# Value and output weights loaded one pair later in the DMA queue that turns the probability planes

## What was changed

After an even unit, SP loads the value and output weights of the pair before, not of its own pair; in pair 2 (i is FIRST) it loads none there, since those of pair 1 are in already. Those of pair 6 are loaded once all units have been turned. Nothing else differs: the waits inside `load_wvo`, its destination and GpSimd's order are the same.

```diff
@@ -358,10 +358,11 @@
                     for z in range(2):
                         turn_plane(n, half, z)
                 i, h = divmod(n, 2)
-                if h == 0:
-                    load_wvo(i)
+                if h == 0 and i > FIRST:
+                    load_wvo(i - 1)
                 elif h == 1 and i + 3 <= LAST:
                     load_wqk(i + 3)
+            load_wvo(LAST - 1)
             sp.wait_ge(qk_ps, LAST)
             sp.dma_start(wqk_sb[:, (LAST - 1) % 2, 0:2 * D], wvo[LAST][:, P:]).then_inc(wo_in, 16)
```

## The computation

```python
# x (2, 128, 256), ctx (2, 2048, 128); 16 heads of 128 in 8 groups that share keys and values
q = (text_hidden @ Wq)          # 16 heads
k = (vision_tokens @ Wk)        # 8 heads, each used by two query heads
v = (vision_tokens @ Wv)
scores = jnp.einsum('bhtd,bhsd->bhts', q, k) / scale
attn = jax.nn.softmax(jnp.where(mask, scores, -jnp.inf), axis=-1)
out = jnp.einsum('bhts,bhsd->bhtd', attn, v)
return out.transpose(...).reshape(B, T_text, 16 * 128) @ Wo
```

## The kernel as it stood

| | |
|---|---|
| median of 3 runs | 175.18 us (174.72 to 181.64) |
| the profiled execution: its time | 174.14 us |
| its span, slowest core (core 3) | 172.3 us (cores 170.3 to 172.3) |
| TensorE products (PE) | busy 157.1 us, 91% |
| VectorE (DVE) | busy 115.0 us, 67% |
| ScalarE (ACT) | busy 107.1 us, 62% |
| GpSimd (POOL) | busy 66.8 us, 39% |
| SP's queue | 71.6% of the DMA engines' time, 26.94 MB |

### Its profile

One profiled execution on the slowest core, in us unless ns is written; L12 is line 12 of the kernel. 1 busy time (PEld: TensorE's weight loads), 2 busy tenths in 40 slices (PEclk: granted clock), 3 DMA queues, 4 the chain that ended last, 5 costly groups with the idle time before them and its releaser, 6 DMA issues.

```text
span 172.3 us, 3163 instructions; the slowest of 8 cores (170.3 to 172.3 us)
## 1 busy us (share of the span) xinstructions
PE 157.1 (91%) x1116; PEld 125.9 (73%) x1116; DVE 115.0 (67%) x364; ACT 107.1 (62%) x174; POOL 66.8 (39%) x78
## 2 busy tenths in 40 slices
PE   5999999989999999599989986895999998999991
PEld 5867888958888768477867855573899897986550
DVE  0599997578597988558879766696242555754641
ACT  2376899763976875667389746946374720775620
POOL 2104992899000078009205900961091351141000
PEclk9999999999999999969999999999699999999999
DMA  5897899999089996999899779919605960000000
GB/s 134 223 309 200 270 308 315 332 221 165 20 160 175 229 209 116 222 178 211 134 202 220 116 177 195 177 27 242 134 2 177 344 211 4 0 0 4 0 4 8
DMA packets 51924, 27.47 MB, mean 159 GB/s; under 512 B 47172, under 2 KB 48196, under 8 KB 51524
## 3 DMA queue, kind: packets, MB, share of 16 engines
q1 hardware_dynamic: 51732, 26.94, 71.6%
q10 hardware_dynamic: 176, 0.33, 0.6%
HBM read 15.69 MB, written 0.03 MB: 91 GB/s over the span
## 4 chain that ended last, share of the span: by engine, by line
PE 33%; issue 28%; POOL 23%; DVE 5%; ACT 4%; DMA 4%; SPq 1%; POOLq 0%; DVEq 0%
POOL wvo_lo L401 6%; POOL yacc L412 5%; POOL wvo_hi L399 4%; PE tr_ps L571 3%; POOL outT_lo L405 3%; POOL planes L439 3%; PE sc_ps L584 2%; DMA pt<-planes 2%; PE sc_ps L550 2%; DMA x_sb<-in_x 2%; PE misc_ps L532 2%; PE sc_ps L554 2%; PE sc_ps L551 2%; PE sc_ps L962 2%; PE sc_ps L848 2%
## 5 line engine op out<-in xcount | busy, mean ns | idle before, releaser
L1263 DVE CUSTOM_DVE_ANT_0 probs<-sc_ps,pen 128x512 f32<-128x512 f32 x63 | 42.0, 685 | 5.3 <-issue 5.2
L1007 ACT ACTIVATE probs<-probs,nmax 128x2048 f32<-128x2048 f32 x16 | 32.2, 2010 | 10.6 <-DVE nmax L1268 10.3
L1282 DVE SCALAR_TENSOR_TENSOR planes<-probs,planes 128x1024 f16<-128x1024 f32 x20 | 27.0, 1348 | 9.3 <-ACT planes L998 6.1
L550 PE MATMUL sc_ps<-ctxT_hi,qk_hi 128*128 128x512 f32 x63 | 29.3, 465 | 0.0
L998 ACT ACTIVATE planes<-probs 128x1024 f16<-128x1024 f32 x20 | 21.0, 1057 | 10.9 <-DMA pt<-planes 10.0
L1274 DVE TENSOR_TENSOR pt<-tr_ps,pt 128x512 fp32r<-128x512 f32 x24 | 16.4, 688 | 15.8 <-ACT pt L986 15.7
L405 POOL TENSOR_TENSOR outT_lo<-outT,outT_hi 128x256 fp32r<-128x256 f32 x7 | 6.2, 880 | 50.6 <-ACT outT_hi L1022 50.6
L554 PE MATMUL sc_ps<-ctxT_hi,qk_lo 128*128 128x512 f32 x63 | 25.2, 400 | 0.2 <-DVE qk_lo L1252 0.2
L551 PE MATMUL sc_ps<-ctxT_lo,qk_hi 128*128 128x512 f32 x63 | 25.1, 399 | 0.0
L986 ACT CAST pt<-tr_ps 128x512 fp32r<-128x512 f32 x24 | 13.7, 591 | 11.6 <-PE tr_ps L571 11.3
L412 POOL TENSOR_TENSOR yacc<-yacc,y_new 128x256 f32<-128x256 f32 x14 | 13.2, 945 | 11.1 <-ACT y_new L1038 10.6
(11 more groups left out here) (268 smaller groups left out, 336.0 us busy)
## 6 DMA issues: line engine op xcount, KB each, us to landing
w_sb<-in_w SPq DMA_DIRECT2D x1, 3072.0 KB, 11.7
w_sb<-in_w SPq DMA_DIRECT2D x1, 2992.0 KB, 20.9
wqk_sb<-in_wqk SPq DMA_DIRECT2D x7, 320.0 KB, 5.1
wvo_sb<-in_wvo SPq DMA_DIRECT2D x7, 320.0 KB, 3.9
win<-in_win_t SPq DMA_DIRECT2D x1, 1288.0 KB, 12.8
ctxT_raw<-in_ctx_t SPq DMA_DIRECT2D x4, 256.0 KB, 7.2
pt<-planes SPq DMA_TRANSPOSE x40, 3.6
wout<-in_wout_t SPq DMA_DIRECT2D x1, 512.0 KB, 8.1
```

The costliest lines, as they stand in the source:

```text
L550: nc.tensor.matmul(score_bank(n, j), qk_hi[:, buf, cols], ctxT_hi[:, js], start=True, stop=False)
L1007: nc.scalar.activation(probs[:, n % 2], probs[:, n % 2], ACT.Exp, bias=nmax[:, n % 2:n % 2 + 1], scale=1.0, accum_out=zsum[:, n:n + 1]).th ...
L1263: nc.vector.tensor_tensor_reduce(probs[:, n % 2, js], score_bank(n, j), pen[:, js], SCALE, -3e38, ALU.add, ALU.max, mx[:, n % 2, j:j + 1]) ...
L1282: nc.vector.scalar_tensor_tensor(out=planes[:, 1, half_of(half)], in0=probs[:, m % 2, half_of(half)], scalar=RAISE, in1=planes[:, 0, half_ ...
```

## Timing with the edit

The changed kernel takes 0.96 of the time of the kernel before, with a 95% interval of 0.950 to 0.970: faster, by 7.0 us of 175. The comparable executions took 168.67 and 167.32 us. Two of the four executions are left out of the ratio, as two cores of a die ran at a lower granted clock in them (0.89 to 0.90); they alone lift the plain median of all four to 172.87. The profiled execution took 168.67 us, its span is 166.9 on core 3, the cores lie between 163.9 and 166.9.

A forecast was written before the change was run, and what follows sets the result against it. SP's queue, its weight loads waiting for GpSimd's splits, was taken as the bound. Queue steps of 8.8 us plus 0.8 to 1.7 for the clock made 9.6 to 10.5; 9.5 off 175.18 gave 165.7, stated as 165.5, range 162.5 to 171.5.

The forecast's parts named there:

- Rival A: SP's queue runs through without the loop's waits for splits: gain 8.8 to 10.5 us, time 164.5 to 166.5; chance 0.62.
- B: The loop of planes or GpSimd-VectorE collisions replace the removed wait, halving the gain: about 5 us, time 170; chance 0.24.
- B's signs: ScalarE's planes at L998 would wait for landings more than the 10 us of the kernel before.
- the collisions: GpSimd's moved splits meeting VectorE's low planes: 1.35 us each, 5.4 at most; nothing new counted in the forecast.
- The wait in the queue: SP's weight load waits for GpSimd's split, holding up odd units' transposes: 22.3 us in five waits, four in the loop.
- The free pace of 13.39: Three later pairs come down to the queue's pace from pair 2 to pair 3, 13.39 us: 5.4 us gained.
- Nothing for pair 2's load: Dropping that load saves SP a 0.57 us issue, but unit 5's first transpose waited for its plane anyway: 0.
- The lower clock, 0.8 to 1.7 us: TensorE's low-clock stretch after unit 13's stall, behind the queue's last step, would disappear: 0.8 to 1.7 us gained.
- TensorE as the next floor: TensorE's own work, 13.5 us a pair, just above the queue's 13.39, would bind by turns with the queue.
- GpSimd beside VectorE: Shared SBUF ports: splits at new places may delay VectorE's low planes; nothing counted, but gain could be as low as 4.1.
- The slack of the later load, 1.8 us: In pair 4 GpSimd's split of the later-landing weights ends 1.8 us before `low_outT` is due: hidden, likewise in later pairs.
- Rival D: Late weights make GpSimd's split hold up `low_outT` and TensorE in four pairs: 7 us slower, 182; chance 0.05.

## Afterwards

### Why the prediction was right, and where its sum was off

The mechanism held: forecast 165.5 us with a range of 162.5 to 171.5; 0.96 of 175.18 is 168.2. The gain is 7.0 where 9.5 was forecast, and the ratio's interval gives 5.3 to 8.7, so 9.5 lies above it. Rival A's own range, 164.5 to 166.5, was missed as well: the time fell between A and B (170), though B's signs are absent, as ScalarE's waits for landings fell, from 10.0 to 6.8 us on core 3, and the collisions did not come. Point by point, from the first transposes of the units, averaged over the eight cores of the two profiled executions:

| step of the queue | before | after | gained | forecast |
|---|---|---|---|---|
| unit 4 to unit 6 | 13.44 | 12.79 | 0.65 | 0 |
| unit 6 to unit 8 | 14.72 | 14.53 | 0.2 | 1.92 |
| unit 8 to unit 10 | 15.25 | 14.23 | 1.0 | 1.84 |
| unit 10 to unit 13 | 24.94 | 20.40 | 4.5 | 5.0 |
| unit 4 to unit 13 | 68.35 | 61.96 | 6.4 | 8.8 |
| unit 13 to the load that waits for pair 6's sums | 14.28 | 14.34 | -0.1 | 0.8 |

**The wait in the queue.** Right, and shown: SP's wait is the cause, with none, part and all of it in five kernels. Its size was that of core 3, the worst of the eight: 12.1 us in the loop there (22.3 less 10.2), 6.0 (core 4, 16.4 less 10.4) to 11.0 on the others, 9.5 on average.

**The free pace of 13.39.** This is the term that was mis-sized. The prediction took the pace from pair 2 to pair 3 of one core as that of all later pairs. Pair 3 to 4 gained 0.2 instead of 1.9 us, pair 4 to 5 1.0 instead of 1.8. For pair 3 to 4 the traces show why, in unit 8's plane. On core 3, before, ScalarE began it at 72.50 after waiting 1.22 us for a landing; its exponential had ended at 71.3 anyway, so no more than 1.2 us could be gained there (1.18 were), and the whole 2.2 us of the queue could not. On six of the other seven cores it did not wait for a landing even before: it followed its exponential within 0.3 us, and nothing was to be gained at that place. SP's stop ahead of unit 7's transposes, 2.4 us on core 3, was 1.1 on average. The prediction asked when the planes of the odd units were ready, and not when those of the next even units could be. For pair 4 to 5 the same cause is likely, but not shown. The choice of the core was the other part: core 3, the slowest, went from 69.0 to 60.9 us, 8.2 of the forecast 8.8; the eight together gained 6.4.

```profile
69.19 2.01 ACT L1007 ACTIVATE probs<-probs,nmax 128x2048 f32<-128x2048 f32 x1 [1.03 <-DVE nmax L1268]
71.10 0.19 ACT L1007 ACTIVATION_READ_ACCUMULATOR probs<-probs,nmax 128x1 f32 x1
72.50 1.06 ACT L998 ACTIVATE planes<-probs 128x1024 f16<-128x1024 f32 x1 [1.22 <-DMA pt<-planes]
```

```profile
69.89 2.01 ACT L1008 ACTIVATE probs<-probs,nmax 128x2048 f32<-128x2048 f32 x1 [1.03 <-DVE nmax L1269]
71.80 0.19 ACT L1008 ACTIVATION_READ_ACCUMULATOR probs<-probs,nmax 128x1 f32 x1
72.11 1.06 ACT L999 ACTIVATE planes<-probs 128x1024 f16<-128x1024 f32 x1
```

The two fences are ScalarE's timeline before and after: exponential of unit 8 with its read of the sum, then the first high plane. After, the plane starts 0.1 us behind the exponential: the exponential now decides.

**Nothing for pair 2's load.** Off by 0.65 us in the other direction. On core 3 all of it lies in unit 5's second transpose, issued in 1.33 us instead of 2.01 now that no 320 KB go ahead of it. That these bytes are the cause is not shown: other transposes, with no load just ahead of them, also took over 2 us to issue (2.11 us for the last one of unit 8 in the changed kernel). Before and after in this order:

```profile
54.37 2.01 SPq L348 DMA_TRANSPOSE pt<-planes  x1
```

```profile
55.11 1.33 SPq L348 DMA_TRANSPOSE pt<-planes  x1
```

**The lower clock, 0.8 to 1.7 us.** Not there: from unit 13 on nothing was gained on average. TensorE's stall for unit 13's planes gave way to one for unit 14's exponential (2.0 us on core 3), with a drop of the clock behind it again on that core: 0.69 over 113 to 117 us. And in the kernel before, the clock had cost little to begin with: over all its executions beside the experiments, 33 cores with 0.995 or more had a mean span of 171.4 us, 54 cores at 0.97 to 0.985 had 171.8.

**TensorE as the next floor.** Its 13.5 us a pair are near the measured pace of 14.2 to 14.5, yet on the cores near full clock taking 1.76 us a pair off changed nothing. What is left there is no single bound: taking away landings for ScalarE, or TensorE's work, moves the wait to a neighbour. On the cores with a lowered clock TensorE is that floor, as the last section shows.

**GpSimd beside VectorE.** The 5.4 us of rival B's collisions did not come. On core 3 the twenty low planes average 1378 ns after and 1348 before, 0.6 us in all.

**The slack of the later load, 1.8 us.** Right for the pair it was worked out for: after the splits of pairs 2 and 3, GpSimd has 2.29 and 1.83 us left before `low_outT`. Wrong was "in later pairs, in the same way": behind the split of pair 5 there is none. GpSimd waits 4.8 to 6.2 us for each landing, and TensorE never waits for GpSimd. (That SP comes to the load in pair 4 at "about 78" is 78.9 by the prediction's own terms; it left at 80.50, long after the split at 73.7, so nothing hangs on it.) Rival D is what the kernel with one more slot of delay shows.

The Trainium skill (page "DMA: Bandwidth & Descriptors", section "Anatomy of one DMA — SWDGE (gpsimd) path") says that DMA engines do not wait on semaphores; any wait is made by the issuing sequencer before dispatch. By that page the wait holds up what its sequencer has still to issue, and no transfer that is already under way. The kernel with the wait put back agrees: its difference to the kernel before is +0.2 us, that of the same transfers without the wait -7.0 (on another chip, each against the kernel before beside it), so the wait costs 7.2.

### What to carry to other kernels

In a queue worked off in order, a wait is priced by what stands behind it, not by what it guards: a load that nobody needed for some ten microseconds held up transposes that were needed at once. Ask a load to wait for something one stage older, or give it a buffer, and check that its landing still comes before the next work on the engine that uses it; here the slack was 2 us at most, in one pair nothing, and one slot more cost 17 us. When the gain is worked out from a free pace, read that pace off more than one stage and more than one core, and ask what the step behind each removed stall waits for as well: here the first removed stall was largely covered by another wait.

### What the runs showed of the hardware

When the wait is gone, TensorE's clock starts to matter. On the second chip cores 2 and 3 had a granted clock of 0.93 to 0.97 in every run of both kernels. In the kernel before, the 12 cores at 0.92 to 0.965 averaged 172.8 us, those of the same chip at 0.965 or more 172.0. In the changed kernel the 12 such cores averaged 169.1 us, the others 165.3. A lowered clock goes with 0.8 us more before and 3.7 us more after, though the distance of the clocks is a little larger after (0.94 against 1.00, where it was 0.94 against 0.99). So on that chip the slowest core, and with it the time, gains less: 0.975 (0.965 to 0.985) instead of 0.96.

The traces of the changed kernel show what sets the pace on such a core. The chain of work that ended last, by engine, for core 3 of the first chip (granted clock 0.986) and for core 3 of the second (0.936):

```profile
PE 43%; DMA 15%; ACT 12%; DVE 11%; issue 9%; SPq 7%; POOL 1%; ACTq 0%; DVEq 0%
```

```profile
PE 85%; DVE 6%; DMA 3%; ACT 3%; issue 1%; POOL 1%; DVEq 0%
```

On cores 2 and 3 of the second chip TensorE waits for nothing at all between 44 and 135 us. The kernel with less work for TensorE fits: these two cores gained 2.6 us from it, the others nothing. That the stalls had hidden the lower clock in the kernel before is argued from this pattern: there is no trace of that kernel on the second chip, and no run changed the clock by itself.
